# An LSTM with a residual sum: y = h + x made by GpSimd instead of VectorE

### What does this kernel compute?

```
def step(carry, xz_t):            # 128 steps, batch 32, H = 512
    prev_h, prev_c = carry
    z = xz_t + prev_h @ Wh        # xz = x @ Wx + b, for all steps
    ai, af, ao, ag = jnp.split(z, 4, axis=1)
    i, f, o = sigmoid(ai), sigmoid(af), sigmoid(ao)
    g = tanh(ag)
    next_c = f * prev_c + i * g
    next_h = o * jnp.tanh(next_c)
    return ((next_h, next_c), next_h)
return x + swapaxes(hs, 0, 1)     # the residual sum: y = x + h
```

### Which lines change?

VectorE's `output` is taken out. GpSimd gets one of its own: for steps before 5 one addition, from step 5 to 126 a multiplication by the unscale factor into y, a wait for it, and an addition of x in place. Between them stand the four reductions over partitions that GpSimd already did. VectorE waits for y of step t - 1 ahead of writing h of step t in fp32. The last step's y stays with VectorE.

```diff
@@ -176,6 +176,7 @@
         hT_ready = sem("hT_ready")
         hi_ready = sem("hi_ready")
         lo_ready = sem("lo_ready")
+        h_whole = sem("h_whole")
         y_ready = sem("y_ready")
         xs_hi = sem("xs_hi")
         xs_lo = sem("xs_lo")
@@ -822,6 +823,7 @@
 
                     add(t, 1)
                     turn(t, 1)
+                    dve.wait_ge(y_ready, t)
                     times_o(t, 0, hT, hT_half)
                     turn_o(1)
                     last_output(0)
@@ -850,21 +853,6 @@
 
             def turn_o(k):
                 nc.vector.transpose(oT[:, halves[k]], ifo[:, k, 2 * HH:3 * HH]).then_inc(oT_ready, 1)
-
-            def output(t, unscale):
-                u = t % YS
-                if u % C == 0 and t >= YS:
-                    dve.wait_ge(stored[u // C], 16 * (t // YS))
-                dve.wait_ge(hT_ready, t + 1)
-                if t < NF:
-                    nc.vector.scalar_tensor_tensor(out=y[:, u, :].rearrange("p (k b) -> p k b", k=KC),
-                                                   in0=hT[:, :].rearrange("p (k b) -> p k b", k=KC), scalar=unscale,
-                                                   in1=x_by_kc[:, :, t, :], op0=ALU.mult,
-                                                   op1=ALU.add).then_inc(y_ready, 1)
-                else:
-                    nc.vector.scalar_tensor_tensor(out=y[:, u, :], in0=hT[:, :], scalar=unscale,
-                                                   in1=x_all[:, t * XC:(t + 1) * XC], op0=ALU.mult,
-                                                   op1=ALU.add).then_inc(y_ready, 1)
 
             def last_output(k):
 
@@ -879,6 +867,8 @@
 
             def plain_h(t):
                 cell(t)
+                if t > 0:
+                    dve.wait_ge(y_ready, t)
                 times_o(t, 0, hT, hT_half)
                 turn_o(1)
                 times_o(t, 1, hT, hT_ready)
@@ -991,7 +981,6 @@
                 split_lo(0, p)
 
             for t in range(T):
-                r = 0 if t + 1 < NA else 1
                 scaled = N32 <= t + 1 < T
                 if t >= TZ:
                     h_by_halves(t)
@@ -999,8 +988,6 @@
                     scaled_h(t)
                 else:
                     plain_h(t)
-                if t + 1 < T:
-                    output(t, h_unscale[r] if scaled else 1.0)
                 (after_even if t % C == 0 else after_odd)(t // C)
                 if t == 0:
                     split_lo(0, 4)
@@ -1045,9 +1032,34 @@
 
         @block.gpsimd
         def _(pool):
-            for i in range(4):
+            def reduce_all(i):
                 pool.wait_ge(most_ready, i + 1)
                 nc.gpsimd.partition_all_reduce(most_all[:, i:i + 1], most[:, i:i + 1], P, RMAX).then_inc(all_ready, 1)
+
+            def output(t, unscale):
+                u = t % YS
+                if u % C == 0 and t >= YS:
+                    pool.wait_ge(stored[u // C], 16 * (t // YS))
+                pool.wait_ge(hT_ready, t + 1)
+                out_y, h, x_t = y[:, u, :], hT[:, :], x_all[:, t * XC:(t + 1) * XC]
+                if t < NF:
+                    out_y, h = (v.rearrange("p (k b) -> p k b", k=KC) for v in (out_y, h))
+                    x_t = x_by_kc[:, :, t, :]
+                if unscale is not None:
+                    nc.gpsimd.tensor_scalar(out_y, h, unscale, None, ALU.mult).then_inc(h_whole, 1)
+                    pool.wait_ge(h_whole, t - N32 + 2)
+                    h = out_y
+                nc.gpsimd.tensor_tensor(out_y, h, x_t, ALU.add).then_inc(y_ready, 1)
+
+            reduce_all(0)
+            for t in range(T - 1):
+                if t + 1 in (N32, NA):
+                    pool.wait_ge(scales_ready, 1 if t + 1 < NA else 2)
+                output(t, None if t + 1 < N32 else h_unscale[0 if t + 1 < NA else 1])
+                if t < 2:
+                    reduce_all(t + 1)
+                elif t == 14:
+                    reduce_all(3)
 
 
 def kernel(x, cond_1024, L0_cond_Wx, L0_cond_Wh, L0_cond_b):
```

### What did one profiled run look like?

How to read it: one execution, slowest core, us unless ns; L and a number is a source line. 1 busy time by engine, 2 the same in 40 slices (tenths; PEclk the granted TensorE clock), 3 DMA queues, 4 the chain that set the end, 5 groups by cost and what they waited for, 6 DMA issues and landing times.

```text
span 658.5 us, 37241 instructions
## 1 busy us (share of the span) xinstructions
PE 651.9 (99%) x16124; PEld 430.1 (65%) x16124; DVE 535.1 (81%) x2444; ACT 421.2 (64%) x1469; POOL 4.5 (1%) x8
## 2 busy tenths in 40 slices
PE   8999999999999999999999999999999999999997
PEld 3334444447767777677677676776776767767786
DVE  4988888898888878878878888888888887887765
ACT  3777887756656656656566566666665665666653
POOL 0010000000000000000000000000000000000000
PEclk9999999999999999999999999999999999999999
DMA  9970000000000000000000000000000000000000
GB/s 347 410 295 18 10 18 19 10 18 20 12 20 20 12 19 21 11 20 20 18 13 21 19 12 20 20 11 21 19 12 19 21 11 20 20 13 19 21 19 20
DMA packets 14612, 27.88 MB, mean 42 GB/s; under 512 B 1776, under 2 KB 11376, under 8 KB 13552
## 3 DMA queue, kind: packets, MB, share of 16 engines
q1 hardware_dynamic: 13392, 24.45, 10.0%
q10 hardware_dynamic: 1056, 1.05, 0.5%
HBM read 17.10 MB, written 8.39 MB: 39 GB/s over the span
## 4 chain that ended last, share of the span: by engine, by line
PE 96%; DVE 2%; ACT 1%; DMA 1%; issue 0%; SPq 0%; DVEq 0%; ACTq 0%
PE z L291 55%; PE z L372 34%; PE z L307 4%; PE z L299 3%; PE z L453 1%; DMA x_all<-in_x 1%; DVE c L783 0%; ACT x_abs L629 0%; DVE c L774 0%; DVE ig L778 0%; DVE cT L787 0%; DVE oT L852 0%; DVE hT_hi L843 0%; ACT ifo L514 0%; ACT ifo L535 0%
## 5 line engine op out<-in xcount | busy, mean ns | idle before, releaser
L514 ACT ACTIVATE ifo<-z 128x128 f32<-128x128 f32 x244 | 68.7, 282 | 171.6 <-PE z L291 171.4
L372 PE MATMUL z<-wh,wx 128*32 128x256 f16 x4800 | 148.3, 273 | 0.0
L291 PE MATMUL z<-wh_hi,hT_hi 128*32 128x512 f16 x1856 | 140.5, 379 | 0.4 <-DVE hT_hi L843 0.3
L291 PE MATMUL z<-wh_lo,hT_hi 128*32 128x512 f16 x1856 | 140.3, 379 | 0.0
L372 PEld LDWEIGHTS z<-wh,wx 128*32 128x32 f16 x4800 | 128.4, 97 | 13.3
L291 PE MATMUL z<-wh_hi,hT_lo 128*32 128x512 f16 x1856 | 120.2, 379 | 0.0
L774 DVE TENSOR_TENSOR c<-ifo,c 128x64 f32<-128x64 f32 x256 | 57.5, 225 | 76.9 <-ACT ifo L514 72.1
L372 PE MATMUL z<-wx_hi,wx 128*32 128x256 f16 x2400 | 111.3, 273 | 0.0
L528 ACT ACTIVATE tanhcT<-cT 128x64 f32<-128x64 f32 x256 | 65.7, 257 | 36.1 <-DVE cT L787 31.2
L291 PEld LDWEIGHTS z<-wh_lo,hT_hi 128*32 128x32 f16 x1856 | 49.7, 97 | 50.5
L291 PEld LDWEIGHTS z<-wh_hi,hT_lo 128*32 128x32 f16 x1856 | 49.7, 97 | 50.5
(11 more groups left out here) (99 smaller groups left out, 823.8 us busy)
## 6 DMA issues: line engine op xcount, KB each, us to landing
out_y<-y SPq DMA_DIRECT2D x63, 128.0 KB, 1.9
x_all<-in_xT SPq DMA_DIRECT2D x15, 512.0 KB, 16.1
wh<-in_wh SPq DMA_DIRECT2D x4, 1024.0 KB, 16.3
wx<-in_wx SPq DMA_DIRECT2D x3, 1024.0 KB, 9.5
wx<-in_wx ACTq DMA_DIRECT2D x2, 512.0 KB, 5.2
x_all<-in_x SPq DMA_DIRECT2D x1, 288.0 KB, 4.0
bias_raw<-in_bias SPq DMA_DIRECT2D x1, 256.0 KB, 3.1
x_all<-in_xT SPq DMA_DIRECT2D x1, 128.0 KB, 19.2
```

Source lines behind the costliest of these rows:

```text
L291: mm = pe.matmul(z_row(t, j), stationary[:, cols + kc * B:cols + (kc + 1) * B], moving[:, kc * W + j * G:kc * W + (j + 1) * G], start=Fals ...
L372: mm = pe.matmul(z_quarter(t, part, j), a[:, first + i * B:first + (i + 1) * B], b(i, j), start=False, stop=True, skip_group_check=True)
L514: nc.scalar.activation(ifo[:, k, 0:2 * HH], zk[:, 0:2 * HH], ACT.Sigmoid, scale=unscale).then_inc(if_ready, 1)
```

### How fast was the old version?

| | before |
|---|---|
| median of 3 runs | 660.8 us |
| profiled execution | 660.32 us |
| its span | 658.5 us |
| TensorE (PE) busy | 651.9 us (99%) |
| VectorE (DVE) busy | 535.1 us (81%) |
| ScalarE (ACT) busy | 421.2 us (64%) |
| GpSimd (POOL) busy | 4.5 us (1%), 8 instructions |
| granted TensorE clock | 1.0 |

### Did it help?

New time over old: 1.0408, so slower.

| | before | after |
|---|---|---|
| median | 660.8 us | 687.39 us (687.26 to 687.47, 3 runs) |
| ratio | | 1.0408 (95% interval 1.0394 to 1.0421) |
| span of the profiled execution | 658.5 us | 685.5 us |
| PE busy | 651.9 us (99%) | 658.5 us (96%) |
| DVE busy | 535.1 us | 520.1 us |

The account below looks back on a forecast made before the run. The prediction took TensorE as the steady stage's limit, with VectorE's step chain just behind. It summed 660.8 - 0.2 + 0.4 (0.2 at the end, 0.2 while weights are prepared) = 661.0 us, range 659.4 to 663.6.

Parts of the forecast that it names:

- so the wait should find y ready: Steady step: two added GpSimd instructions take 2.1 us at three times VectorE's 0.35 us, within 4.6 us.
- the steps in which the weights are prepared: Early steps preparing weights: 0.2 us of added time put into the sum.
- strongest way to the other side: GpSimd holds up h's low half or gate products about 0.3 us in 12 steps: 3.6 us, 664.4 us; slower 0.27.
- the 0.35 us instruction of each step: VectorE, between h's low half and the next gate product: removing it nearly only lengthens an idle stretch.
- 44 us of work: VectorE: work taken off by removing one 0.35 us instruction a step, 0.35 x 127.
- a little might come back where VectorE has weight work to catch up: Steps with VectorE weight work: a little of TensorE's 5.8 us waiting for fp16 h returns, at most about 1 us.
- the 0.2 us put down for the last six steps: Last six steps: whatever delays the low half of h delays TensorE; 0.2 us added to the sum.

### Why was the prediction wrong?

The prediction said no measurable change, 661.0 us in a range of 659.4 to 663.6; the measured time is 687.4 us.

**The main cause.** GpSimd also does four reductions over partitions that set the fp16 scales, and the change puts y between them. Six times GpSimd went from a tensor instruction to the reduction or back with no longer wait for an operand in between, and each time it stood idle: for 5.8 to 10.1 us on the way to the reduction and for 6.8 to 7.6 us on the way back. VectorE needs the second and third reduction ahead of its next cell: it waited 9.15 and 7.60 us for them where it had waited 0.24 us each, and the recurrence came out 8.7 and 7.5 us later in steps 1 and 2. Around the fourth reduction both gaps stand behind each other (y of step 14 done, 5.8 us, reduction, 7.6 us, y of step 15), and h of step 16 waited 7.8 us for that y. After the second stall, in which TensorE had been idle for 5.0 us, its granted clock was partly at the 1.2 GHz level (mean 0.64) and a product with Wh took 5.53 us instead of 3.62; that cost 1.3 us. It makes 8.7 + 7.5 + 1.3 + 7.9 = 25.4 of the 26.6 us. Four additions of one element a partition put between the reductions of the kernel before, with y left on VectorE, cost 16.5 us by themselves (677.1 us); y on GpSimd in steps 0 to 17 alone gave 687.6 us; and y of the other 109 steps on GpSimd, behind the reductions, 660.7 us, the time of before.

**The step that failed** is this one: two instructions of at most 2.1 us in a window of 4.6 us, "so the wait should find y ready". It measured a steady step and was applied to all. The instructions do take only about 1.2 us in a steady step (0.71 and 0.46), well inside the bound. But in steps 0 to 16 GpSimd has other work in its queue, and the diff showed it: reductions between the y's. The prediction gave the steps in which the weights are prepared 0.2 us and never followed what waits for the second and third reduction, or for a y that stands behind the fourth; there 25.4 us were lost. The kernel before had a clue in its timeline: VectorE stood idle for 0.24 us until a reduction was done and read its result at once, so anything that delays a reduction goes straight into the step chain. That a change from one kind of instruction to the other costs GpSimd 6 to 10 us could not be seen there, as no tensor instruction stood right beside a reduction.

**The "strongest way to the other side"** (a GpSimd instruction holding up VectorE's two-operand work, 3.6 us, 664.4 us) did not make the loss, and its 3.6 us are a seventh of it; 664.4 us also lay outside the range that the prediction gave. Overlaps do stretch instructions: the 50 instructions of VectorE that make the fp16 rest of a sum of x parts took 0.68 us on average where they took 0.48 before, and GpSimd's addition up to 1.54 us beside VectorE's 1.3 us operations, against 0.46 alone. The Trainium skill, page "SBUF — State Buffer", section "Who interferes with whom", says that a VectorE instruction with two SBUF inputs contends with a GpSimd instruction that reads SBUF, and these numbers agree. But hardly any of it reaches later work: from step 5 to 15, where the long overlaps are, the changed kernel's lag went from 17.07 to 16.82 us, and with y on GpSimd from step 18 on, where the same 50 instructions took 0.68 us as well, the kernel took 660.7 us.

**What held.** Taking the 0.35 us instruction of each step off VectorE brings next to nothing, as the time mostly lengthens a wait for ScalarE: 72.1 us of such waits before, 79.2 us after. The "44 us of work" were too many, though: VectorE's busy time fell by 15.0 us only (535.1 to 520.1). The instructions had partly overlapped with their neighbours (one started at 400.99 and ran 0.34 us, the next started at 401.25), and others became longer, the 50 just named by 9.9 us in all. The forecast that a little might come back where VectorE has weight work to catch up came true in one step: in step 8 the lag fell by 0.28 us, and so it did with y on GpSimd in steps 0 to 17 alone, but not with y left on VectorE. The steady step stays at 4.88 to 4.89 us. Of the 0.2 us put down for the last six steps 0.04 us were measured with y on GpSimd there and the reductions undisturbed (from step 120 to 126, 27.18 us against 27.14).

**What fills the gap** the traces don't show: the profile has no instruction in it. The Trainium skill, page "GPSIMD Engine Reference", section "2.1 Instruction dispatch", describes a cost like it: the first call to a freshly loaded GpSimd kernel pays about 6 us for bringing in its code, with no visible instruction in the profile. The traces agree in size toward the second and third of the disturbed reductions (6.0 and 5.8 us), less so toward the first (10.1) and on the way back (6.8 to 7.6), and they agree in leaving nothing to see: in two of the gaps (56.2 to 63.0 and 132.8 to 140.3 us) the profile has not even a DMA packet. They add that the cost recurs with each change, in both directions. That the gap is such a load is thus an inference; that it comes with each change of kind, and that it made the loss, is shown.

### What carries over to other kernels?

Before giving an idle engine new work, list what it already does and in which order, and ask which of it is needed at once: GpSimd was 1% busy, and the 1% was on the critical path. On GpSimd keep instructions of one kind together: a change between tensor instructions and a reduction over partitions cost 6 to 10 us, unless its queue was free for that long ahead of the need. Work taken off an engine ahead of an idle stretch is worth next to nothing (here 0.3 us), so such a move can at best be about neutral.

### What had not been expected

- The gap passes while GpSimd waits for a semaphore: with all reductions done first and y on GpSimd from step 18 on, the first multiplication had 17.4 us of idling ahead of it and followed its h by 0.24 us; with four one-element additions between the reductions, the fourth reduction came 61.4 us behind an addition and followed its input at once. Two tiny instructions to get the gap over before the first y were worth nothing (660.68 us with them, 660.57 without).
- The first gap toward a reduction was 10.1 us (10.9 with the one-element additions, 10.4 with y on GpSimd in steps 0 to 17 alone), the later ones 5.8 to 6.1. During the first the DMA engines were full (share 1.03, 408 GB/s), during the later ones nearly idle (0.06 and 0.01). That the two are linked wasn't tried.
- In the profile, whose times of single GpSimd instructions are rough, a multiplication with a scalar per partition took GpSimd 0.70 us and an addition of two tiles 0.46 us when nothing disturbed it, both at 128x128 fp32, though the multiplication has one tile less to read.
- From step 26 to 126 the changed kernel fell back by another 1.2 us, though the same instructions in the same steps behind undisturbed reductions fell back by only 0.15. The rest belongs to y on GpSimd in these steps: with y on GpSimd in steps 0 to 17 alone the lag stood at 26.77 us both at step 27 and at step 124. Why the same instructions cost more in the changed kernel stays open.
